# Layer-2 attention of a decoder on one core: the logarithm of the softmax sum is carried with the row maximum, and the mask is added by VectorE

## The chip, the cores and the metric

The kernel runs on one core of one Trainium2 chip. The metric is device time in microseconds (us) of one execution, and the median of the runs of a kernel stands for it.

## The reference, cut to what matters

The model is a decoder of four layers on four sequences of 512 rows and 512 columns, with a layer norm after each part. The change lies in layer 2, whose self attention and cross attention run as one stage of the kernel. Both have 16 heads of 32 columns and a causal mask:

```python
q = (x @ WQ_w.T + WQ_b).reshape(b, s, NH, HD).transpose(0, 2, 1, 3)
k = (x @ WK_w.T + WK_b).reshape(b, s, NH, HD).transpose(0, 2, 1, 3)
v = (x @ WV_w.T + WV_b).reshape(b, s, NH, HD).transpose(0, 2, 1, 3)
scores = jnp.einsum('bhqd,bhkd->bhqk', q, k) * (1.0 / math.sqrt(HD))
causal = jnp.triu(jnp.ones((s, s), dtype=bool), k=1)
scores = jnp.where(causal, -jnp.inf, scores)
attn = jax.nn.softmax(scores, axis=-1)
out = jnp.einsum('bhqk,bhkd->bhqd', attn, v)
out = out.transpose(0, 2, 1, 3).reshape(b, s, h)
return out @ WO_w.T + WO_b
```

The cross attention is the same without biases, with keys and values made from a context of 128 columns.

## The kernel before

The program has 11 stages. The function `l2_attn` (L2137) is the one of interest. It works on eight blocks of 512 rows: blocks 0 to 3 are the four sequences of the self attention, blocks 4 to 7 those of the cross attention, whose k and v products are a quarter as long. Its work is divided into ticks. `order()` (L2179) is a hand-written list of steps; each engine has its own function (`tensor`, `scalar`, `vector`, `gpsimd`, `loads` for the DMA queue of SP) that walks this one list in order and issues its own share of each step. So a step on an engine stands behind all earlier steps on that engine. A block has 16 ticks (called ticks 0 to 15, `u` in the code).

The softmax is computed transposed, in two passes over the scores:

- **first** (one tick: one tile of 128 queries, four heads). TensorE (PE) makes the scores of the four heads, queries on partitions, over the 128, 256, 384 or 512 keys seen so far (the width grows every four ticks of a block); for each head a product of an identity with a tile of -1e30 adds the causal mask onto the diagonal tile (L2326). VectorE (DVE) takes the negated row maximum of two heads at a time (L2432). Both products of a tick go into the pair of PSUM slots `S`.
- **maxparts, maxrows** (every fourth tick). DVE splits 16 maxima of each query into three bf16 parts (`split3`, L677), PE transposes them, DVE copies them out as `NM` (L2443).
- **second** (17 ticks after first; LAG). PE makes the scores again, keys on partitions, for one tile of keys and the 512, 384, 256 or 128 queries that see it (a width that shrinks from tick to tick, the widest at ticks 1, 5, 9 and 13), and adds the negated maxima by a product with `SEL`. ScalarE (ACT) takes the exponential of two heads at a time into `PT` (L2406), and GpSimd (POOL) clears what the mask hides (L2474, the "select").
- **pv** (two ticks later). PE multiplies `PT` by `V` for four heads, and by `ONE`, a tile of ones, which gives the sum of each query, broadcast over 32 rows (banks `OB` and `ZB`, one each).
- **over** (after the fourth pv of a group). DVE takes the reciprocal of the sums (L2448) and multiplies (L2451) into `OT`.
- **q, k, v, out** are the projections, one a tick at most ticks, each in two halves: "begins" comes before second, the rest after it. Their two PSUM banks `R` are shared with the transposes of x (**xt**), of the maxima, and with the router; ACT copies q, k, xt and, in the cross attention, v (L2385 to L2400), DVE the others. At ticks 6, 7, 14 and 15 of a block stands an **out**: POOL adds the bias (`XB`, L2480), DVE adds it to the product and takes the layer norm's statistics (L2459, L248, L250), and the tick after, the norm (L266).

`S.take` waits for the last reader of a slot. Both slots are taken ahead of the four products, and they alternate between first and second:

```python
s = [S.take("s1", n, j, by=((dve, "mx", n, j),)) for j in range(2)]   # L2321
s = [S.take("s2", n, j, by=((act, "p", n, j),)) for j in range(2)]    # L2338
```

So second cannot begin before DVE has reduced all of this tick's first, and the next first not before ACT has taken both exponentials.

Beside this work run the ternary weights of a later layer on DVE (L1925 to L1946), and from block 6 on the router of the next stage for each finished tile: a transpose and a copy by ACT (L2022), an exponential with an accumulator output (L2025), some 15 small DVE operations (L2036 to L2080), and eight scatters by POOL (L2133). After block 7's first ticks come 17 ticks with only second, pv and out, here called the drain.

Of the kernel before, what the change touches and what calls it, by code (L numbers as in the profile page):

```python
# [5 lines left out]
BF16 = mybir.dt.bfloat16  # L6
# [2130 lines left out]
def l2_attn(k):  # L2137
# [12 lines left out]
    PT = [k.alloc([4, 512]) for _ in range(4)]  # L2150
    NS = k.alloc([4, 32], BF16)
    NM = [k.alloc([512], BF16) for _ in range(2)]
    SEL, stg = k.alloc([4, P], BF16), k.alloc([4, P])
    mres, RZ, MX, ONE = k.alloc([16]), k.alloc([512]), k.alloc([2, 4, 4]), k.alloc([32])
# [4 lines left out]
    S, R, OB, ZB = k.banks(0, 2, 2), k.banks(4, 2), k.banks(6, 1), k.banks(7, 1)  # L2159
# [19 lines left out]
    def order():  # L2179
# [86 lines left out]
    def tensor():  # L2266
        part = ternary_pe(k, R)
        for what, n in order():
# [47 lines left out]
            elif what == "first":  # L2316
# [4 lines left out]
                s = [S.take("s1", n, j, by=((dve, "mx", n, j),)) for j in range(2)]  # L2321
                for g in range(4):
                    k.mm(s[g // 2][:, g % 2, 0:keys], QT[b % 2][heads[g], m, t4 * P:t4 * P + P], KT[b % 2][heads[g], m, 0:keys],
                         True, False)
                for g in range(4):
                    t = k.mm(s[g // 2][:, g % 2, keys - P:keys], k.idb, k.mq, False, True)  # L2326
# [19 lines left out]
            elif what == "pv":  # L2346
                m, kt = divmod(u, 4)
                _, q0 = seen(kt)
                if kt == 0:
                    ob = OB.take("o", n // 4, by=((dve, "ot", n // 4),))  # L2350
                    zb = ZB.take("z", n // 4, by=((dve, "rz", n // 4),))
                pe.wait_ge(pool, "pm", n)
                pe.wait_ge(act if b >= 4 else dve, "v", 4 * b + kt)
                pe.wait_ge(pool, "one")
                for g in range(4):
                    k.mm(ob[heads[g], q0:512], V[b % 2][:, kt, 32 * (4 * m + g):32 * (4 * m + g) + 32], PT[n % 4][:, g, 0:512 - q0],
                         kt == 0, kt == 3)
                for g in range(4):
                    t = k.mm(zb[heads[g], q0:512], ONE, PT[n % 4][:, g, 0:512 - q0], kt == 0, kt == 3)
# [16 lines left out]
    def scalar():  # L2376
        act.wait_ge(dma, "w_bq", 0)
        act.wait_ge(dma, "w_bk", 0)
        for what, n in order():
# [6 lines left out]
            elif what in ("q", "k"):  # L2386
# [3 lines left out]
                to = (QT if what == "q" else KT)[b % 2][:, m, :]  # L2390
                if b >= 4:
# [894 lines left out]
```

## Time and profile before

| | |
|---|---|
| median of three runs | 5159.9 us (5152.36 to 5162.22) |
| span of the profiled execution | 5166.4 us |
| PE, DVE, ACT, POOL busy in the span | 87%, 58%, 32%, 33% |
| mean granted clock of PE | 0.929 of full speed |
| the stage `l2_attn` | some 2395 to 3460 us of the span |

A float32 product is two matmul instructions (two passes) in the trace. The profile shows one execution, in microseconds from the start of its span. Busy time is the time in which an engine executes. A group of instructions of one line shows after the bar the idle time of its engine just before them, and what ended it. The granted clock is that of PE, as a share of 2.4 GHz; it has two levels, 1.00 and 0.50.

### The profile page before, as it was taken

To read this page: it belongs to the slowest core of one execution; us is meant where nothing else is said; L and a number is where in the kernel's file an instruction comes from. 1 tells how busy PE (TensorE), PEld (TensorE's weight loads), DVE (VectorE), ACT (ScalarE), POOL (GpSimd) and SP (SyncE) were. 2 spreads that over 40 slices of the span, in tenths; PEclk is the share of its full clock that TensorE was granted. 3 is DMA by queue.
4 is the path that set the end of the run, shared out by engine and by line. 5 is a ranking of instruction groups with operands and counts; after the bars stand their busy time and mean duration, and the time that the engine had idled before them with its cause. 6 is when DMAs were issued, how large, how long until landed. Compare 5 with 4: busy or idle time off the path is not lost.

```text
span 5166.4 us, 65665 instructions
## 1 busy us (share of the span) xinstructions
PE 4480.2 (87%) x22935; PEld 2378.7 (46%) x23000; DVE 3019.7 (58%) x5466; ACT 1678.7 (32%) x3306; POOL 1696.2 (33%) x1860
## 2 busy tenths in 40 slices
PE   7996888899999758787999888849999998898688
PEld 6773222244445544554333333325555554343466
DVE  5885777668877976884455565632333232555622
ACT  1112666522113315663222322202212121454422
POOL 1223222100116853552011113455555554111511
PEclk9997999999997678999999999869999999899899
DMA  4330000100000002000011110028999987200000
GB/s 140 99 92 12 2 2 2 63 26 1 0 1 1 1 16 107 1 1 29 31 28 60 32 48 18 18 62 216 238 235 239 217 208 152 89 1 17 3 15 19
DMA packets 154390, 327.67 MB, mean 63 GB/s; under 512 B 25841, under 2 KB 39665, under 8 KB 152498
## 3 DMA queue, kind: packets, MB, share of 16 engines
q1 hardware_dynamic: 106370, 222.50, 13.3%
q0 software_dynamic: 46976, 100.56, 10.0%
q8 instruction: 189, 3.10, 0.3%
q14 instruction: 135, 1.11, 0.1%
q10 hardware_dynamic: 720, 0.40, 0.0%
HBM read 377.91 MB, written 79.30 MB: 88 GB/s over the span
## 4 chain that ended last, share of the span: by engine, by line
PE 65%; DVE 17%; ACT 6%; issue 4%; POOL 4%; DMA 3%; another core or an unknown queue 0%; SPq 0%; DVEq 0%; ACTq 0%; POOLq 0%
PE ps L205 60%; PE ps L210 5%; DVE arena L867 2%; ACT arena L2406 2%; ACT arena L841 1%; DVE ps L1386 1%; DVE ps L1409 1%; DVE arena L2432 1%; DMA moe_y<-arena 1%; DVE arena L248 1%; ACT arena L834 1%; POOL moe_slots L2133 1%; ACT arena L1771 1%; DVE arena L1378 1%; DVE arena L2448 1%
## 5 line engine op out<-in xcount | busy, mean ns | idle before, releaser
L205 PE MATMUL ps<-arena 128*128 128x512 f32 (+19 forms) x18679 | 3929.8, 453 | 391.2 <-ACT arena L1786 54.1
L205 PEld LDWEIGHTS ps<-arena 128*128 128x128 f32 (+6 forms) x18744 | 1856.3, 165 | 2273.5 <-issue 1210.8
L210 PE MATMUL ps<-arena 128*128 128x128 f32 (+2 forms) x3232 | 419.6, 269 | 256.8 <-DVE arena L266 54.6
L210 PEld LDWEIGHTS ps<-arena 128*128 128x128 f32 (+2 forms) x3232 | 342.5, 139 | 426.2 <-issue 191.8
L2890 POOL DMA_INDIRECT moe_y<-arena x191 | 304.8, 1596 | 299.8 <-DVE arena L2859 238.9
L256 POOL TENSOR_SCALAR arena<-arena 128x1 f32<-128x1 f32 x160 | 52.5, 328 | 956.4 <-DVE arena L250 953.6
L2406 ACT ACTIVATE arena<-ps 128x1024 f32<-128x1024 f32 (+3 forms) x256 | 166.6, 703 | 582.9 <-PE ps L205 568.7
L867 DVE TENSOR_REDUCE arena<-ps 128x2 f32<-128x1024 f32 x256 | 303.9, 1219 | 86.5 <-PE ps L205 85.8
L2432 DVE TENSOR_REDUCE arena<-ps 128x2 f32<-128x256 f32 (+3 forms) x256 | 199.2, 820 | 261.2 <-PE ps L205 256.9
L2842 DVE SCALAR_TENSOR_TENSOR arena<-ps,arena 128x128 f32<-128x128 f32 x382 | 103.6, 313 | 411.1 <-ACT arena L2829 325.0
L841 ACT ACTIVATE arena<-ps 128x512 f32<-128x512 f32 x512 | 278.1, 598 | 129.3 <-PE ps L205 124.4
L2474 POOL TENSOR_SCALAR_AFFINE_SELECT arena<-arena 128x512 f32<-128x512 f32 x128 | 82.1, 642 | 709.3 <-ACT arena L2406 709.1
L2829 ACT ACTIVATE arena<-ps 128x192 f32<-128x192 f32 x191 | 63.5, 332 | 689.4 <-PE ps L205 664.4
L205 PE MATMUL ps<-r,r 128*128 128x512 f32 x1024 | 249.4, 406 | 26.2 <-DVE r L3135 24.8
L2859 DVE COPY arena<-ps 128x512 f32<-128x512 f32 x191 | 123.2, 687 | 221.5 <-PE ps L205 221.5
L205 PEld LDWEIGHTS ps<-r,r 128*128 128x128 f32 x1024 | 198.8, 195 | 75.4 <-DVE r L3135 26.5
L2883 POOL DMA_INDIRECT arena<-moe_x,arena x191 | 190.0, 995 | 124.4 <-PE ps L210 81.0
L1700 POOL TENSOR_TENSOR arena<-arena 128x1024 f32<-128x1024 f32 x64 | 164.5, 2590 | 161.7 <-DVE arena L1700 160.5
L353 DVE MAX8 arena<-arena 128x8 f32<-128x512 f32 x304 | 211.3, 695 | 10.5
L351 DVE MATCH_REPLACE8 arena<-arena 128x512 f32<-128x512 f32 x304 | 205.4, 676 | 0.0
L2619 ACT ACTIVATE arena<-ps,arena 128x128 f32<-128x128 f32 (+3 forms) x256 | 132.0, 526 | 127.1 <-DVE arena L2647 126.5
L2644 DVE TENSOR_REDUCE arena<-ps 128x2 f32<-128x256 f32 (+3 forms) x128 | 105.0, 820 | 103.5 <-PE ps L205 103.5
(310 smaller groups left out, 3957.1 us busy)
## 6 DMA issues: line engine op xcount, KB each, us to landing
arena<-in_L_ffn_gu SPq DMA_DIRECT2D x191, 768.0 KB
arena<-in_L_ffn_dn SPq DMA_DIRECT2D x191, 256.0 KB
arena<-in_L_ffn_dn SPq DMA_DIRECT2D x191, 128.0 KB
arena<-in_L_ffn_w SPq DMA_DIRECT2D x64, 256.0 KB
moe_y<-arena SPq DMA_DIRECT2D x34, 256.0 KB
arena<-in_L_ffn_w_gate SPq DMA_DIRECT2D x32, 256.0 KB
arena<-in_L_ffn_w_up SPq DMA_DIRECT2D x32, 256.0 KB
arena<-in_L_ffn_w_down SPq DMA_DIRECT2D x32, 256.0 KB
```

The source lines that it names most:

```text
L205: return self.nc.tensor.matmul(out, lhsT, rhs, start=start, stop=stop, skip_group_check=True)
L210: return self.nc.tensor.transpose(out, in_, ident[0:n, 0:n])
L351: nc.vector.match_replace(k.tw, k.tm8, k.tw if j else s, -3.0e38).then_inc(*(dve.done() if j else dve.done("tfree", n)))
L353: nc.vector.max(k.tm8, k.tw).then_inc(*dve.done())
L841: nc.scalar.activation(PT[v][:, t4].rearrange("p h n -> p (h n)"), S2.of("s2", i, j), ACT.Exp).then_inc(*act.done("p", i, j))
L867: nc.vector.tensor_reduce(MX[:, i % 2, 2 * j:2 * j + 2], S1.of("s1", i, j), AX.X, ALU.max, negate=True).then_inc(*dve.done("mx", i, j))
L1700: return f(o[:, :, 0 if op == ALU.add else 1, :], v[:, :, 0, :], v[:, :, 1, :], op)
L2406: nc.scalar.activation(PT[n % 4][:, 2 * j:2 * j + 2, 0:512 - q0], S.of("s2", n, j)[:, :, 0:512 - q0], ACT.Exp, scale=SC).then_inc(*act.don ...
L2432: nc.vector.tensor_reduce(MX[:, i % 2, 2 * j:2 * j + 2, m], S.of("s1", n, j)[:, :, 0:keys], AX.X, ALU.max, negate=True).then_inc(*dve.done ...
L2619: nc.scalar.activation(JK[g % 2][:, 0:keys], S.of("s", n, g // 2)[:, g % 2, 0:keys], ACT.Exp, bias=SM[:, i % 2, 0, h:h + 1], scale=SC, acc ...
L2883: nc.gpsimd.indirect_dma_start(XG[n % NX], None, XD, bass.IndirectOffsetOnAxis(ap=TT[:, n:n + 1].bitcast(U32), axis=0)).then_inc(rows_in[n ...
L2890: nc.gpsimd.indirect_dma_start(YD[n % 2], bass.IndirectOffsetOnAxis(ap=TT[:, n:n + 1].bitcast(U32), axis=0), YG[n % 4], None, compute_op=A ...
```

## The change

It is all in `l2_attn`.

- The factor of the scores (`SC`) is applied to q when ACT copies it (and once to its bias), no longer in the exponential of second.
- The mask products on PE go. Each head of a first gets a fused instruction on DVE instead: it adds a row `MASK` (zeros, then the diagonal tile) to the scores in PSUM, negates, writes the row to one of six buffers `SR` and puts the running minimum into `MX`.
- A new step, **sums**, in the same tick after second: ACT takes the exponential of each of the four rows with an accumulator output, so that `ZS` holds the sums, and once in four ticks the logarithm of 16 of them (`LZ`).
- **maxparts** waits for that logarithm and subtracts it from the negated maximum before the split. It moves from the fourth tick of a group to the next tick, and maxrows one tick further, behind pv.
- The exponentials of second are so normalized. The products with `ONE`, the bank `ZB` and the reciprocals go; over is a copy (the new L2470), and `OB` has two banks.

```diff
-    S, R, OB, ZB = k.banks(0, 2, 2), k.banks(4, 2), k.banks(6, 1), k.banks(7, 1)
+    S, R, OB = k.banks(0, 2, 2), k.banks(4, 2), k.banks(6, 2)
@@ order
-                if u % 4 == 3:
-                    yield "maxparts", t // 4
             if u % 4 == 0 and 0 < t <= 128:
-                yield "maxrows", t // 4 - 1
+                yield "maxparts", t // 4 - 1
...
+            if u % 4 == 1 and 4 < t < 130:
+                yield "maxrows", t // 4 - 1
...
+            if t < 128:
+                yield "sums", t
@@ tensor
-                s = [S.take("s1", n, j, by=((dve, "mx", n, j),)) for j in range(2)]
+                s = [S.take("s1", n, j, by=((dve, "tt", 4 * n + 2 * j + 1),)) for j in range(2)]
                 for g in range(4):
-                    k.mm(s[g // 2][:, g % 2, 0:keys], ...
-                         True, False)
-                for g in range(4):
-                    t = k.mm(s[g // 2][:, g % 2, keys - P:keys], k.idb, k.mq, False, True)
+                    t = k.mm(s[g // 2][:, g % 2, 0:keys], ...
+                             True, True)
...
-                for g in range(4):
-                    t = k.mm(zb[heads[g], q0:512], ONE, PT[n % 4][:, g, 0:512 - q0], kt == 0, kt == 3)
@@ scalar
+        nc.scalar.preload_act_table_set("natural_log_exp_and_others")
...
+            elif what == "sums":
+                i, m = divmod(n, 4)
+                keys, _ = seen(i)
+                act.wait_ge(act, "lz", i - 2)
+                for g in range(4):
+                    s = SR[(4 * n + g) % 6][:, 0:keys]
+                    act.wait_ge(dve, "tt", 4 * n + g)
+                    nc.scalar.activation(s, s, ACT.Exp, bias=MX[:, i % 2, g, m:m + 1], scale=-1.0, accum_out=ZS[:, i % 2, g, m:m + 1]
+                                         ).then_inc(*act.done("e", 4 * n + g))
+                if m == 3:
+                    act.wait_ge(act, "e", 4 * n + 3)
+                    act.wait_ge(dve, "ns", i - 2)
+                    nc.scalar.activation(LZ[:, i % 2], ZS[:, i % 2], ACT.Ln).then_inc(*act.done("lz", i))
@@ vector, first
-                for j in range(2):
-                    dve.wait_ge(pe, "s1", n, j)
-                    nc.vector.tensor_reduce(MX[:, i % 2, 2 * j:2 * j + 2, m], ..., AX.X, ALU.max, negate=True
+                for g in range(4):
+                    h = 4 * n + g
+                    dve.wait_ge(pe, "s1", n, g // 2)
+                    dve.wait_ge(act, "e", h - 6)
+                    nc.vector.tensor_tensor_reduce(SR[h % 6][:, 0:keys], S.of("s1", n, g // 2)[:, g % 2, 0:keys], MASK[:, 512 - keys:512],
+                                                   -1.0, 3.0e38, ALU.add, ALU.min, MX[:, i % 2, g, m:m + 1]).then_inc(*dve.done("tt", h))
@@ vector, maxparts and over
-                dve.wait_ge(dve, "mx", 4 * n + 3, 1)
+                dve.wait_ge(act, "lz", n)
                 dve.wait_ge(pe, "mr", n - 1)
+                nc.vector.tensor_tensor(nb, MX[:, n % 2], LZ[:, n % 2], ALU.subtract).then_inc(*dve.done("nb", n))
...
-                nc.vector.reciprocal(RZ, ZB.of("z", n)).then_inc(*dve.done("rz", n))
...
-                nc.vector.tensor_tensor(OT[b % 2][:, m, :], OB.of("o", n), RZ, ALU.mult).then_inc(*dve.done("ot", n))
+                nc.vector.tensor_copy(OT[b % 2][:, m, :], OB.of("o", n)).then_inc(*dve.done("ot", n))
```

On PE, ticks 4 and 5 of a block of the cross attention, before. The shape is that of the result: 128x256 x4 is first, 128x128 x4 behind it the mask, 32x384 and 32x256 are pv with V and with ONE, 128x128 x8 is second, 128x512 a short product, L210 the transposition of the maxima:

```order
L205 MATMUL ps<-arena 128x256 x4
L205 MATMUL ps<-arena 128x128 x4
L210 MATMUL ps<-arena 128x128
L205 MATMUL ps<-arena 32x384 x8
L205 MATMUL ps<-arena 128x128 x8
L205 MATMUL ps<-arena 128x512
L205 MATMUL ps<-arena 128x256 x4
L205 MATMUL ps<-arena 128x128 x4
L205 MATMUL ps<-arena 32x256 x8
```

and with the change:

```order
L205 MATMUL ps<-arena 128x256 x4
L205 MATMUL ps<-arena 32x384 x4
L205 MATMUL ps<-arena 128x128 x8
L205 MATMUL ps<-arena 128x512
L205 MATMUL ps<-arena 128x256 x4
L205 MATMUL ps<-arena 32x256 x4
L210 MATMUL ps<-arena 128x128
```

The four 128x128 of the mask behind first are gone, pv has four products instead of eight, and the transposition of the maxima (L210) has moved from ahead of the pv of tick 4 to behind the pv of tick 5.

On ACT, ticks 13 to 15 of a block of the self attention, before (L2406 is the exponential of second, L2394 the copy of q or k):

```order
L2406 ACTIVATE arena<-ps 128x1024 x2
L2394 ACTIVATE arena<-ps,arena 128x512
L2406 ACTIVATE arena<-ps 128x2x384 x2
L2406 ACTIVATE arena<-ps 128x2x256 x2
L2406 ACTIVATE arena<-ps 128x2x128 x2
L2394 ACTIVATE arena<-ps,arena 128x512
```

and with the change (L2408 and L2396 are the same, L2417 is sums, L2422 the logarithm):

```order
L2408 ACTIVATE arena<-ps 128x256 x2
L2417 ACTIVATE arena<-arena 128x512 x4
L2396 ACTIVATE arena<-ps,arena 128x512
L2408 ACTIVATE arena<-ps 128x1024 x2
L2417 ACTIVATE arena<-arena 128x512 x4
L2396 ACTIVATE arena<-ps,arena 128x512
L2408 ACTIVATE arena<-ps 128x768 x2
L2417 ACTIVATE arena<-arena 128x512 x4
```

The four sums stand between the exponentials of second and the copy of q or k.

On DVE, around an over and the next first (here of 256 keys), before:

```order
L2432 TENSOR_REDUCE arena<-ps 128x2 x2
L2448 RECIPROCAL arena<-ps 128x512
L2451 TENSOR_TENSOR arena<-ps,arena 128x512
L2432 TENSOR_REDUCE arena<-ps 128x2 x2
L680 CAST arena<-arena 128x4x4
L682 TENSOR_TENSOR arena<-arena 128x16
L684 CAST arena<-arena 128x4x4
```

and with the change (L2452 is the fused instruction, two rows of the program for each head: the main one and a read of the accumulator; L2470 is the copy of over, L2443 is v):

```order
L2452 ISA arena<-ps,arena 128x256
L2452 ISA arena 128x1
L2470 COPY arena<-ps 128x512
L2452 ISA arena<-ps,arena 128x256
L2452 ISA arena 128x1
L2452 ISA arena<-ps,arena 128x256
L2452 ISA arena 128x1
L2452 ISA arena<-ps,arena 128x256
L2452 ISA arena 128x1
L2452 ISA arena<-ps,arena 128x256
L2452 ISA arena 128x1
```

Two reductions have become four pairs, the reciprocal has gone, and maxparts (L680 and what follows) no longer stands between the firsts shown; it comes one tick later.

## Rows read from the trace of the kernel before

**Rows 1.** Blocks 1, 4, 7: busy us (instructions) of PE, PEld, DVE, ACT, POOL; PEclk, DMA, GB/s.
```profile
2489.00:2596.00 107.00, 99.66 (x695) 39.49 (x693) 50.84 (x79) 28.86 (x43) 9.39 (x15) 0.96 0.09 30
2835.00:2941.00 106.00, 92.38 (x740) 36.98 (x738) 58.79 (x94) 29.81 (x48) 18.45 (x29) 1.00 0.09 23
3160.00:3273.00 113.00, 89.79 (x713) 39.75 (x709) 67.97 (x152) 26.67 (x48) 40.51 (x51) 0.86 0.06 20
```

**Rows 2.** Groups by line and shape, 2395 to 3400: busy us, mean ns | idle before, releasers.
```profile
L2448 DVE RECIPROCAL arena<-ps 128x512 f32<-128x512 f32 x32 | 107.3, 3352 | 16.5 <-PE ps L205 16.5
...
L205 PEld LDWEIGHTS ps<-arena 32*128 32x128 f32 x2048 | 86.0, 191 | 244.3 <-ACT arena L2406 82.7 <-DVE arena L2432 72.8 <-issue 48.6
...
L2432 DVE TENSOR_REDUCE arena<-ps 128x2 f32<-128x1024 f32 x64 | 75.2, 1218 | 75.4 <-PE ps L205 75.4
...
L205 PE MATMUL ps<-arena 128*128 128x128 bf16 x512 | 52.5, 227 | 0.0
```

**Rows 3.** Timeline of PE, ACT and DVE, block 3, ticks 12 to 15: start, length.
```profile
2803.05 1.50 PE L205 MATMUL ps<-arena 128*32 128x384 f32 x16
...
2812.69 2.41 PE L205 MATMUL ps<-arena 32*128 32x512 f32 x14 [1.43 <-DVE arena L2432]
2816.15 1.14 PE L205 MATMUL ps<-arena 32*128 32x512 f32 x8 [1.05 <-ACT arena L2406]
...
2817.29 0.91 PE L205 MATMUL ps<-arena 128*128 128x128 bf16 x19
...
2814.07 1.94 ACT L2406 ACTIVATE arena<-ps 128x1024 f32<-128x1024 f32 x2 [4.57 <-PE ps L205]
...
2810.18 2.36 DVE L2432 TENSOR_REDUCE arena<-ps 128x2 f32<-128x1024 f32 x2 [4.12 <-PE ps L205]
...
2817.55 2.36 DVE L2432 TENSOR_REDUCE arena<-ps 128x2 f32<-128x1024 f32 x2 [4.42 <-PE ps L205]
...
2824.72 0.69 DVE L2459 TENSOR_TENSOR arena<-arena,ps 128x512 f32<-128x512 f32 x1 [0.82 <-POOL arena L2480]
...
2826.27 1.19 DVE L2432 TENSOR_REDUCE arena<-ps 128x2 f32<-128x1024 f32 x1
```

**Rows 4.** Timeline of DVE alone at 3345: three instructions that wait for nothing.
```profile
3345.15 0.69 DVE L2071 TENSOR_TENSOR arena<-arena 128x512 f32<-128x512 f32 x1
3345.76 0.17 DVE L2075 TENSOR_SCALAR arena<-arena 128x8 uint32<-128x8 f32 x1
3345.83 0.17 DVE L2076 COPY arena<-arena 128x8 f32<-128x8 f32 x1
```

**Rows 5.** Timeline of ACT, layer-3 attention: exp with a sum, the next; then a group (mean ns).
```profile
4505.09 0.68 ACT L2619 ACTIVATE arena<-ps,arena 128x512 f32<-128x512 f32 x1
...
4505.75 0.68 ACT L2619 ACTIVATE arena<-ps,arena 128x512 f32<-128x512 f32 x1
...
L2619 ACT ACTIVATE arena<-ps,arena 128x128 f32<-128x128 f32 x64 | 22.8, 366 | 27.4 <-DVE arena L2647 27.2
```

**Rows 6.** Timeline of ACT, then of DVE, block 6, tick 10.
```profile
3116.55 0.34 ACT L2025 ACTIVATE arena<-arena 128x64 f32<-128x64 f32 x1
...
3117.01 0.16 DVE L2041 RECIPROCAL arena<-arena 128x1 f32<-128x1 f32 x1 [0.68 <-ACT arena L2025]
```

**Rows 7.** Busy time in short stretches: block 4 ticks 1 to 5, then block 7.
```profile
2837.00:2863.00 26.00, 22.11 (x222) 9.05 (x220) 12.13 (x22) 10.39 (x16) 3.53 (x6) 1.00 0.20 52
3170.00:3190.00 20.00, 14.23 (x142) 7.57 (x143) 14.23 (x46) 6.50 (x15) 2.97 (x5) 0.94 0.01 1
3190.00:3200.00 10.00, 9.25 (x48) 3.80 (x46) 4.00 (x10) 1.91 (x3) 2.40 (x3) 0.50 0.02 2
```

**Rows 8.** The chain of waits in the drain: start, length, what.
```profile
3329.93 3.37 DVE arena L2448
...
3370.08 1.45 PE ps L205 x16
...
3371.55 3.37 DVE arena L2448
```

More of the change, by code:

```diff
@@ L2149, in l2_attn @@
     QT, KT, V, OT = ([k.alloc([4, 512]) for _ in range(2)] for _ in range(4))
-    PT = [k.alloc([4, 512]) for _ in range(4)]
+    PT = [k.alloc([4, 512 - P * kt]) for kt in range(4)]
     NS = k.alloc([4, 32], BF16)
     NM = [k.alloc([512], BF16) for _ in range(2)]
-    SEL, stg = k.alloc([4, P], BF16), k.alloc([4, P])
-    mres, RZ, MX, ONE = k.alloc([16]), k.alloc([512]), k.alloc([2, 4, 4]), k.alloc([32])
+    SEL, SR = k.alloc([4, P], BF16), [k.alloc([512]) for _ in range(6)]
+    stg = k.shaped(SR[5], [4, P])
+    MASK, mres, nb = k.alloc([512]), k.alloc([16]), k.alloc([4, 4])
+    MX, ZS, LZ = k.alloc([2, 4, 4]), k.alloc([2, 4, 4]), k.alloc([2, 4, 4])
     ternary_place(k)
@@ L2376, in scalar @@
     def scalar():
+        nc.scalar.preload_act_table_set("natural_log_exp_and_others")
         act.wait_ge(dma, "w_bq", 0)
         act.wait_ge(dma, "w_bk", 0)
+        nc.scalar.activation(BQ, BQ, ACT.Copy, scale=SC).then_inc(*act.done("bq"))
+        act.wait_ge(act, "bq")
         for what, n in order():
@@ L2390, in scalar @@
                 to = (QT if what == "q" else KT)[b % 2][:, m, :]
+                scale = SC if what == "q" else 1.0
                 if b >= 4:
-                    nc.scalar.activation(to, R.of(what, n), ACT.Copy).then_inc(*act.done(what, n))
+                    nc.scalar.activation(to, R.of(what, n), ACT.Copy, scale=scale).then_inc(*act.done(what, n))
                 else:
-                    nc.scalar.activation(to, R.of(what, n), ACT.Identity, bias=(BQ if what == "q" else BK)[:, m:m + 1]).then_inc(
-                        *act.done(what, n))
+                    nc.scalar.activation(to, R.of(what, n), ACT.Identity, bias=(BQ if what == "q" else BK)[:, m:m + 1], scale=scale
+                                         ).then_inc(*act.done(what, n))
             elif what == "v" and n >= NT:
@@ L2414, in vector @@
         dve.wait_ge(pool, "ns0")
+        nc.vector.tensor_copy(MASK[:, 3 * P:4 * P], k.mq).then_inc(*dve.done("mask"))
+        dve.wait_ge(pool, "mask0")
+        dve.wait_ge(dve, "mask")
         part = ternary_dve(k, R)
@@ L2428, in vector @@
                 keys, _ = seen(i)
-                for j in range(2):
-                    dve.wait_ge(pe, "s1", n, j)
-                    dve.wait_ge(dve, "ns", i - 2)
-                    nc.vector.tensor_reduce(MX[:, i % 2, 2 * j:2 * j + 2, m], S.of("s1", n, j)[:, :, 0:keys], AX.X, ALU.max, negate=True
-                                            ).then_inc(*dve.done("mx", n, j))
+                dve.wait_ge(dve, "ns", i - 2)
+                for g in range(4):
[4 more added lines that the diff above has]
+                                                   -1.0, 3.0e38, ALU.add, ALU.min, MX[:, i % 2, g, m:m + 1]).then_inc(*dve.done("tt", h))
             elif what == "maxparts":
-                dve.wait_ge(dve, "mx", 4 * n + 3, 1)
+                dve.wait_ge(act, "lz", n)
                 dve.wait_ge(pe, "mr", n - 1)
-                split3(k, ("ns", n), [NS[:, :, 4 * r:4 * r + 4] for r in range(3)], MX[:, n % 2],
+                nc.vector.tensor_tensor(nb, MX[:, n % 2], LZ[:, n % 2], ALU.subtract).then_inc(*dve.done("nb", n))
+                dve.wait_ge(dve, "nb", n)
+                split3(k, ("ns", n), [NS[:, :, 4 * r:4 * r + 4] for r in range(3)], nb,
                        mres.rearrange("p (a b) -> p a b", b=4))
@@ L2467, in gpsimd @@
         nc.gpsimd.memset(NS, 0.0).then_inc(*pool.done("ns0"))
-        nc.gpsimd.memset(ONE, 1.0).then_inc(*pool.done("one"))
+        nc.gpsimd.memset(MASK[:, 0:3 * P], 0.0).then_inc(*pool.done("mask0"))
         nc.gpsimd.memset(k.tones, 1.0).then_inc(*pool.done("tones"))
```

14 lines of the change are left out of this document (5 added, 9 removed).

## The prediction

> **What bounds the kernel now.** The change touches one stage, the layer-2 attention, from 2395 to about 3460 of a span of 5166.4 us. I read its stretches first: TensorE (PE) works 99.66 of the 107 us of block 1, 92.38 of the 106 of block 4 and 89.79 of the 113 of block 7 [rows 1]. So PE closes nearly every tick early in the stage and less of them later. The groups say who closes the rest: PE's weight loads for the scores sat idle 82.7 us for the exponentials (L2406) and 72.8 us for the reductions (L2432) [rows 2].
>
> The timeline of tick 13 of block 3 shows that ring, with every link in rows [rows 3]. The pair of reductions starts at 2810.18 and ends 2.36 us later; "second" begins at 2812.69, since both its banks are freed by that pair; the first exponential starts 1.38 us after it; two exponentials take 1.94; the next "first" begins at 2816.15, since both its banks are freed by them; and 1.40 us later the next reduction starts. 2.36 + 0.14 + 1.38 + 1.94 + 0.14 + 1.40 = 7.36 us, the whole tick. PE's load does not appear in it. In tick 14 the end is set by another chain, exponentials, select, XB on POOL, then layer norm on DVE, which starts at 2824.72 and lets the next reduction in at 2826.27 [rows 3].
>
> I walked the 128 starts of the reductions in this way and sorted the ticks. 38 are closed by PE's own load (twelve each in blocks 1 and 2, eight in block 3, two each in 4, 5 and 6), 66 by a chain like the two above, 16 belong to block 0 and 8 to places priced by themselves below.
>
> **What PE loses.** The 16 matmuls (eight products of two passes) of one "pv" of width 384 start at 2803.05 and take 1.50 us [rows 3]; half belong to ONE and go. Without the tail at the end I take 0.64 us for eight, and with the mean width of 320 columns 0.53. The four mask products: the second of them starts at 2817.29 and the reduction that waits for them at 2817.55 [rows 3], so I take 0.25 us (their busy time, 52.5 us in 512 [rows 2], would say 0.41). A tick closed by PE so loses at most 0.78 us. In half of them the cover ends earlier: at 512 keys the new reductions come too late, and at ticks 1, 5, 9 and 13 the exponentials of the widest key tile close the ring. Tick by tick that leaves 0.65 on average: 38 x 0.65 = **25 us less**.
>
> **What DVE gains and loses.** Two reductions of 1024 elements (mean 1218 ns [rows 2], 2.36 us for the pair [rows 3]) become four fused instructions of 512 elements, each with a read of its accumulator. No row shows one. The nearest: a TENSOR_TENSOR of 512 lasts 0.69 us and its neighbour starts 0.61 after it; a small one follows the next after 0.07 [rows 4]. For ACT the same pair of main instruction and accumulator read recurs every 0.66 us at 512 [rows 5], 0.57 of which is the main one. I take 0.61 + 0.08 = 0.69 per head, and 2.87 us for four with the last tail: 0.51 more than the pair, for any width, since only the fixed part grows. The lower bound is four at 0.61 with a free read, 2.52; the upper is four at full length with a full read, 4 x (0.69 + 0.17) = 3.44. The overlap in the rows speaks for the middle. In a ring the 0.51 stands against 0.25 from the mask: 0.26 a tick, and **66 x 0.26 = 17 us more**. The 32 reciprocals, 107.3 us [rows 2], fall away, but in most ticks they lie beside the XB chain or the exponentials and are worth nothing: in tick 14 the layer norm waited for POOL, not for them [rows 3]. In block 1, which has no "out", and in block 7 they show: 2.6 us less. OT in a second bank saves waits that are inside these terms.
>
> **What ACT gains.** 512 exponentials with a sum. At 0.66 us for 512 keys, and less for fewer as 0.68 falls to 0.366 us at 128 [rows 5], four take 2.65, 2.2, 1.8 or 1.35 us a tick, 256 us in all, to ACT's 29.81 in the 106 us of block 4 [rows 1]. They stand behind the exponentials of "second", so in a ring tick they run while PE does "first" and DVE works: from the end of the exponentials to the next "second" pass 0.14 + 1.15 + 2.87 + 0.14 = 4.3 us, against 2.65 + 0.6 for an eviction. They fit, and the ring of six SR buffers holds. What waits behind them is the eviction of q, k, v and xt, and in blocks 6 and 7 the router's exponential L2025. DVE waits for that at 3117.01 already (0.68 us, started on ACT at 3116.55), with the next reductions behind it [rows 6]. Now four sums come ahead: 2.2 us at ticks 9 and 10 of block 6 (tick 9 through the eviction of k, whose bank the router's transpose takes), 1.4 and 1.3 at ticks 1 and 2 of block 7, 1.4 at its tick 10. Sum **8.5 us more**. The logarithms are 32 of 16 elements, hidden, and the program still has one table load in the stage.
>
> **Block 0** has no "second": eleven ticks closed by PE lose the mask, **2.5 us less**. **The drain** after tick 127 has no reductions. Two reciprocals stand in the chain itself at 3.37 us each (3329.93, 3371.55 [rows 8]), the first partly beside ACT's work. Shorter "pv" (1.45 us before the last reciprocal [rows 8]), no wait for the only OB bank and no reciprocal give 2.1, 2.2 and 3.9 us at its three turns, and 0.5 at its start: **8.7 us less**. The run of scatters on POOL behind them is fixed and moves with them.
>
> **The clock.** Block 4 ran at a granted clock of 1.00, its ticks 1 to 5 with PE 22.11 of 26 us busy. Block 7 had PE 14.23 of 20 us busy and then 0.50 of the clock for ten us, PE's lower level of 1.2 GHz [rows 7]. The five ticks lose 5 x 0.78 us of PE's work and become slightly longer, 18.2 of 27.4 us or 66%, below those 71%. I expect one such fall in each of blocks 4 to 6. Ten us at half clock held 9.25 us of PE's work [rows 7], 4.6 more than at full clock, of which idle time can take about a third of ten; I leave 1.6 us each, **5 us more**.
>
> Sum: -25 + 17 - 2.6 + 8.5 - 2.5 - 8.7 + 5 = **-8 us**. It is made on an execution whose span, 5166.4 us, lies 6.5 above the median of the runs, 5159.9; as a difference it goes onto the median: **5152 us**.
>
> **Rivals.**
> *PE was the bound everywhere (faster).* Then the 66 ring ticks lose 0.65 as well: 104 x 0.65 + 2.5 + 2.6 + 8.7 - 8.5 = 73 less, 5087. For it: PE's busy share of 85 to 93%. Against it: the ring of 7.36 us that closes without PE's load [rows 3]. Chance 0.13.
>
> *The four fused instructions do not overlap (slower).* At 3.44 us instead of 2.87, "second" starts 0.57 later in the 66 ring ticks and in a dozen PE ticks of 512 keys: 78 x 0.57 = 44 more than my sum, 5196. It decides once four take over about 3.0. For it: one main instruction and one read of each is a form no row shows. Against: neighbours overlap by 0.08 [rows 4]. Chance 0.15. The Trainium skill, VectorE: DVE Perf Modes, "The DRAIN you can't avoid", says the next Vector instruction does not start until the pipe is empty, which would be this case; the trace does not agree, a successor starting at 0.61 of 0.69 us.
>
> *The fused instruction runs at half the rate (slower).* With a source in PSUM and one in SBUF and a running minimum beside the write, 512 elements would take about 1.22 us, as 1024 do in a reduction [rows 2]: 2.2 us more at 512, 1.3 at the mean, in about 100 ticks: 130 more, 5282. Against: TENSOR_TENSOR runs at full rate. Chance 0.03. The Trainium skill, Vector Engine (DVE) Microarchitecture Reference, "7. Points that are easy to get wrong", has halved throughput for this family with two non-bf16 SBUF sources, because no port is left for the accumulator; here one is in PSUM, and no row here shows either case.
>
> *The clock falls through blocks 4 to 7 (slower).* If a third of their some 430 us is at half clock, 14 times ten us at 1.6 us: 23, of which 5 are counted, so 18 more, 5170. Block 7's mean of 0.86 [rows 1] speaks for it, block 4's unbroken 1.00 with 87% busy against. Chance 0.12.
>
> *The change doesn't do what it says*: a table load for each logarithm and back. The program order has one, so 0.02.
>
> **How the numbers follow.** My case keeps 0.55 with a range of its own of 5132 to 5172 (bounds of the fused instruction near the middle, of the mask, and of the clock). A difference of 0.2%, 10 us, is about what can be told from none. Of the 0.55, 0.28 lie below 5150, 0.22 within, 0.05 above. Faster 0.28 + 0.13 = 0.41; same 0.22 + 0.04 of the clock's case = 0.26; slower 0.05 + 0.15 + 0.03 + 0.08 + 0.02 = 0.33. For eight in ten the range runs from 5100, which leaves out part of the first rival, to 5196, which takes in the second.
>
> **What would show it.** Right: ticks 2 to 4 and 8 of blocks 1 and 2 about 1 us shorter, ticks 13 to 15 of block 4 equal or longer, more idle time of PE's weight loads for the fused instructions than 72.8 us, four of them within 2.9 us at 512; two ticks of block 6 longer by 2 us; the drain shorter by 9; the clock below 1.00 somewhere in blocks 4 to 6. Wrong: four of them in over 3.2 us, or ring ticks that got shorter by more than 0.3 us, or PE idle for ACT's evictions in blocks 1 to 3.

## The result, and the profile after

The changed kernel takes 5136.4 us (median of seven runs, 5126.0 to 5142.25) against 5159.9 for the kernel before on the same chip. The ratio is 0.9964 with a 95% interval of 0.9955 to 0.9974, so the change saves 18.6 us (13 to 23); the two medians alone are 23.5 us apart. I forecast 8 us less, with "faster" as the likeliest of the three signs (0.41), and a range of 5100 to 5196. Below, one execution of e1 (7484 us) and one of e8 (13668 us), both at a far lower granted clock, do not enter the ratios.

The first line of the page of the changed kernel; its span was 5166.4 before:

```profile
PE 4411.3 (86%) x21464; PEld 2330.8 (45%) x21464; DVE 2939.4 (57%) x6235; ACT 1955.4 (38%) x4363; POOL 1697.5 (33%) x1860
```

The busy time in blocks 1, 4, 6 and 7, to be laid beside [rows 1] (columns as there: PE, PEld, DVE, ACT, POOL, the granted clock, DMA share, GB/s):

```profile
2487.00:2587.10 100.10, 87.78 (x532) 33.08 (x536) 43.65 (x175) 60.75 (x171) 9.57 (x15) 0.96 0.10 32
2812.70:2916.60 103.90, 85.65 (x553) 31.74 (x552) 49.17 (x191) 64.25 (x180) 18.74 (x29) 0.95 0.09 24
3019.30:3137.60 118.30, 93.93 (x576) 38.08 (x577) 56.90 (x226) 65.71 (x186) 23.68 (x35) 0.88 0.10 30
3137.60:3255.30 117.70, 87.66 (x533) 36.94 (x531) 58.71 (x252) 58.62 (x172) 40.88 (x52) 0.75 0.06 19
```

Block 1 went from 107 to 100.1 us and block 4 from 106 to 103.9, but block 7 from 113 to 117.7, at a clock of 0.75 instead of 0.86. ACT's busy time in block 4 went from 29.81 to 64.25. The groups by line and shape, from 2395 to 3400 (busy, mean ns, idle before and what ended it):

```profile
L2452 DVE CUSTOM_DVE_ANT_0 arena<-ps,arena 128x512 f32<-128x512 f32 x128 | 80.7, 687 | 69.9 <-PE ps L205 57.2 <-issue 12.4 <-ACT arena L2417 0.3
L2417 ACT ACTIVATE arena<-arena 128x512 f32<-128x512 f32 x128 | 90.5, 715 | 4.3 <-DVE arena L2452 4.3
L205 PEld LDWEIGHTS ps<-arena 32*128 32x128 f32 x2048 | 89.9, 199 | 281.1 <-DVE arena L2452 94.1 <-ACT arena L2408 70.5 <-DVE arena L2457 31.7
```

PE's weight loads for the scores now wait 94.1 us for DVE, where it was 72.8, and 70.5 for the exponentials, where it was 82.7 [rows 2]. Next, DVE alone in tick 12 of block 4, two of the four fused instructions at 512 keys and the last:

```profile
2883.80 0.69 DVE L2452 CUSTOM_DVE_ANT_0 arena<-ps,arena 128x512 f32<-128x512 f32 x1 [2.88 <-issue]
2884.42 0.08 DVE L2452 DVE_READ_ACCUMULATOR2_ANT arena<- 128x1 f32 x1
2884.42 0.68 DVE L2452 CUSTOM_DVE_ANT_0 arena<-ps,arena 128x512 f32<-128x512 f32 x1
...
2885.64 0.69 DVE L2452 CUSTOM_DVE_ANT_0 arena<-ps,arena 128x512 f32<-128x512 f32 x1
2886.25 0.08 DVE L2452 DVE_READ_ACCUMULATOR2_ANT arena<- 128x1 f32 x1
```

The next fused instruction starts 0.61 us after the last one, at the same moment as the read of the accumulator. So the read costs nothing, and four take 2885.64 + 0.69 - 2883.80 = 2.53 us. That was my lower bound, and only 0.17 more than the pair of reductions [rows 3].

**Block by block.** The profile of before was a long execution for its kernel, so a second one was taken (below). The stage starts with POOL's first memset, some 17 us ahead of block 0, and ends with the last scatter. A block or tick starts with its first reduction (or fused instruction); block 7 ends at the start of the last one.

| us | before | before, second | after |
|---|---|---|---|
| block 0 | 83.7 | 83.6 | 82.5 |
| blocks 1 to 5 | 560.3 | 560.4 | 532.3 |
| block 6 | 110.3 | 109.7 | 118.2 |
| block 7 | 113.0 | 106.8 | 117.7 |
| last reduction to the last OT | 102.7 | 99.4 | 90.6 |
| last reduction to the end | 185.9 | 178.0 | 172.5 |
| the stage | 1069.9 | 1055.0 | 1039.8 |

Against the second profile the stage lost 15 us: 1 in block 0, 28 in blocks 1 to 5 and 5.5 in the drain, while block 6 gave back 8.5 and block 7 10.9. In the blocks before 6 no tick differs by more than 0.1 us between the two profiles of before, nor by more than 0.03 between two of the changed kernel (e9 below), so single ticks can be compared. Where PE's clock falls to its lower level in a tick, that shows in it as well.

### The profile page after: what moved, and what is told of

The parts are those of the page before. It is cut to its first block and busy times, and to the rows that moved or that the text cites. A ratio compares the mean times of both kernels' runs of the same rounds, so it can differ in the third digit from the quotient of the medians.

```text
span 5138.1 us, 64665 instructions
## 1 busy us (share of the span) xinstructions
PE 4411.3 (86%) x21464; PEld 2330.8 (45%) x21464; DVE 2939.4 (57%) x6235; ACT 1955.4 (38%) x4363; POOL 1697.5 (33%) x1860
## 5 line engine op out<-in xcount | busy, mean ns | idle before, releaser
L205 PE MATMUL ps<-arena 128*128 128x512 f32 (+19 forms) x17208 | 3857.1, 464 | 427.6 <-ACT arena L1786 50.6
L205 PEld LDWEIGHTS ps<-arena 128*128 128x128 f32 (+7 forms) x17208 | 1806.0, 171 | 2273.2 <-issue 1128.7
L210 PE MATMUL ps<-arena 128*128 128x128 f32 (+2 forms) x3232 | 422.1, 270 | 261.0 <-DVE arena L266 57.1
L210 PEld LDWEIGHTS ps<-arena 128*128 128x128 f32 (+2 forms) x3232 | 344.0, 140 | 446.1 <-issue 204.6
L2452 DVE CUSTOM_DVE_ANT_0 arena<-ps,arena 128x512 f32<-128x512 f32 (+3 forms) x512 | 220.5, 487 | 243.7 <-PE ps L205 219.3
L2408 ACT ACTIVATE arena<-ps 128x1024 f32<-128x1024 f32 (+3 forms) x256 | 166.2, 701 | 363.9 <-PE ps L205 363.9
L2417 ACT ACTIVATE arena<-arena 128x512 f32<-128x512 f32 (+3 forms) x512 | 280.1, 556 | 20.4 <-DVE arena L2452 20.4
```

What stands on the lines that cost most here:

```text
L205: return self.nc.tensor.matmul(out, lhsT, rhs, start=start, stop=stop, skip_group_check=True)
L210: return self.nc.tensor.transpose(out, in_, ident[0:n, 0:n])
L2408: nc.scalar.activation(PT[n % 4][:, 2 * j:2 * j + 2, :], S.of("s2", n, j)[:, :, 0:512 - q0], ACT.Exp).then_inc(*act.done("p", n, j))
L2417: nc.scalar.activation(s, s, ACT.Exp, bias=MX[:, i % 2, g, m:m + 1], scale=-1.0, accum_out=ZS[:, i % 2, g, m:m + 1]).then_inc(*act.done("e ...
L2452: nc.vector.tensor_tensor_reduce(SR[h % 6][:, 0:keys], S.of("s1", n, g // 2)[:, g % 2, 0:keys], MASK[:, 512 - keys:512], -1.0, 3.0e38, ALU ...
```

## The experiments

All ratios are to the kernel before on the same chip, with 95% intervals. The change itself stands at 0.9964. The theory from the traces: PE's shorter load paid more than forecast, the fused form cost less, and the sums, which stand in ACT's queue ahead of the router's and of k's copy, took most of it back in blocks 6 and 7 (theory A). The rivals: the reciprocals were what paid, or blocks 6 and 7 grew for another reason, the clock above all. The first four runs price the parts one by one; each has one profile, and each ratio is good to 5 to 8 us either way.

**The mask products alone go** (e7). The first pass has no mask at all then:

```diff
-                    k.mm(s[g // 2][:, g % 2, 0:keys], QT..., KT..., True, False)
-                for g in range(4):
-                    t = k.mm(s[g // 2][:, g % 2, keys - P:keys], k.idb, k.mq, False, True)
+                    t = k.mm(s[g // 2][:, g % 2, 0:keys], QT..., KT..., True, True)
```

> The kernel before without the four mask products of each first, and no mask anywhere in the first pass (the row maximum then includes masked keys; the second pass is masked by the select as before). My prediction's term: 0.25 us in every tick but the layer norm ones, 104 ticks and block 0: 26 to 28 us less, ratio 0.9947. Theory from e3 (fused +0.17 in every tick, and e3 0.06 shorter in ring ticks, 0.33 in PE ticks): 0.23 in ring ticks, 0.34 in PE ticks: 28 us less, ratio 0.9945. Rival (the mask products are hidden, and e3 gained in another way): 5 us less or under, ratio above 0.999.

Measured: 5130.5 us, 0.9953 (0.9938 to 0.9968), so 24 us less (16 to 32). By its median this is more than the whole change saves, though the two intervals overlap.

**The DVE part alone** (e3): the same, and the pair of reductions becomes four fused instructions that add the mask. (The exponentials' buffers `PT` shrink to make room; waits are left out here.)

```diff
-                for j in range(2):
-                    nc.vector.tensor_reduce(MX[...], S.of("s1", n, j)[:, :, 0:keys], AX.X, ALU.max, negate=True)
+                for g in range(4):
+                    h = 4 * n + g
...
+                    nc.vector.tensor_tensor_reduce(SR[h % 4][:, 0:keys], S.of("s1", n, g // 2)[:, g % 2, 0:keys],
+                                                   MASK[:, 512 - keys:512], -1.0, 3.0e38, ALU.add, ALU.min, MX[...])
```

> The kernel before with the DVE part alone: the mask products go from PE, and four fused instructions add the mask and take the maximum; no sums, ONE products and reciprocals as before. The result is the same. My prediction's terms: fused +0.51 us a tick, mask -0.25, so ring ticks +0.26 and PE ticks -0.25: about +7 us, ratio 1.001. Theory from the trace after: four fused instructions take 2.53 us at 512 and 0.92 at 128 against 2.36 and 0.76 for the pair, +0.17 a tick, so with the mask's 0.25 every tick outside the layer norm ones is about 0.1 shorter: 5 to 15 us less, ratio 0.997 to 0.999. Rival: the mask products are 0.4 us each tick, 30 us less, ratio 0.994.

Measured: 5135.2 us, 0.9966 (0.9953 to 0.9979). Against e7 the fused form costs 0.0013, some 7 us, by the ratios, which is less than their intervals can tell apart; the ticks below show it more finely.

**The products with ONE alone go** (e6); the reciprocal is taken of the other bank, so DVE's work stays and the output is not the right one:

```diff
-                for g in range(4):
-                    t = k.mm(zb[heads[g], q0:512], ONE, PT[n % 4][:, g, 0:512 - q0], kt == 0, kt == 3)
...
-                nc.vector.reciprocal(RZ, ZB.of("z", n))
+                nc.vector.reciprocal(RZ, OB.of("o", n))
```

> The kernel before without the products with ONE (eight matmul instructions of each pv, 0.53 us on average by my prediction); the reciprocal is taken of the other bank, so that DVE's work stays and the output is not the reference's. My prediction's terms: 38 ticks that PE closes lose up to 0.53, about 17 us, and 2 in the drain: 19 less, ratio 0.9963. Theory from the traces: more ticks are closed by PE than I sorted so (8, 10, 12 of every block, 2 to 5 of blocks 1 to 3): from e3 to the run without sums the blocks 1 to 5 lose 23 us, so 25 us less here, ratio 0.995. Rival (clock falls eat it, or OB's second bank was what paid): under 12 us less, ratio above 0.9977.

Measured: 5135.4 us, 0.9961 (0.9947 to 0.9975), 20 us less. In blocks 1 to 5, 47 of 80 ticks became shorter by over 0.1 us each, 23.5 us together; 4.0 came back in five others, each 0.75 to 0.93 longer, and in each of the five PE's clock was at its lower level for a part of the tick.

Starts of the first reduction of ticks 8, 9 and 10 of block 4. First the second profile of before:

```profile
2880.12 1.82 DVE L2432 TENSOR_REDUCE arena<-ps 128x2 f32<-128x768 f32 x2 [0.45 <-PE ps L205]
...
2887.11 1.82 DVE L2432 TENSOR_REDUCE arena<-ps 128x2 f32<-128x768 f32 x2 [3.99 <-PE ps L205]
...
2893.73 0.96 DVE L2432 TENSOR_REDUCE arena<-ps 128x2 f32<-128x768 f32 x1 [4.20 <-PE ps L205]
```

Then the run without ONE:

```profile
2871.13 1.82 DVE L2429 TENSOR_REDUCE arena<-ps 128x2 f32<-128x768 f32 x2 [0.45 <-PE ps L205]
...
2877.47 1.82 DVE L2429 TENSOR_REDUCE arena<-ps 128x2 f32<-128x768 f32 x2 [3.34 <-PE ps L205]
...
2884.09 0.96 DVE L2429 TENSOR_REDUCE arena<-ps 128x2 f32<-128x768 f32 x1 [4.20 <-PE ps L205]
```

Tick 8 fell from 6.99 to 6.34 us and tick 9 stayed at 6.62. The same reading in the other runs gives a table that sorts ticks by what closes them:

| tick of block 4, us | before | no mask (e7) | fused (e3) | no ONE (e6) | after |
|---|---|---|---|---|---|
| 8 (PE's load) | 6.99 | 6.76 | 6.76 | 6.34 | 5.96 |
| 10 (PE's load) | 6.61 | 6.29 | 6.29 | 6.39 | 6.07 |
| 9 (ring) | 6.62 | 6.39 | 6.56 | 6.62 | 6.56 |
| 14 (layer norm chain) | 8.72 | 8.72 | 8.90 | 8.72 | 8.92 |

A tick that PE closes loses with the mask and with ONE, and does not feel the fused form. The ring tick loses 0.23 with the mask, gets 0.18 back with the fused form and does not feel ONE. The layer norm chain feels DVE alone.

**The reciprocals alone go** (e4): over is the copy of the change, ONE stays, and the output is not normalised.

> The kernel before with over as a copy: the 32 reciprocals (107.3 us of DVE) are left out, so the output is not normalised; the products with ONE stay. My prediction's terms: 2.6 us in blocks 1 and 7 and about 5 in the drain: 8 us less, ratio 0.9985. Rival (the reciprocals were what the change gained by): 20 us less or more, ratio 0.996 or below.

Measured: 5150.9 us, 0.9997 (0.9988 to 1.0006). 107 us of DVE's busy time are worth 1.5 us, with an interval that takes in no gain at all and ends at 6, below my 8. From the last reduction to the last OT it took 95.4 us instead of 99.4, as the chain in the drain says. Against the second profile of before, block 1 became 1.4 us shorter and block 2 1.6 longer; blocks 3 to 6 stayed within 1.2.

**The sums alone go** (e2), from the changed kernel: no exponentials with a sum, no logarithms, so that the output is not normalised.

> The changed kernel without the exponentials that give the sums and without their logarithms (the second scores carry the maximum alone, so the output is not normalised). It leaves out 512 + 32 ACT instructions, 280 us of ACT's busy time. Theory A: they cost what blocks 6 and 7 lost to them, about 22 us, and little elsewhere: 5114 us, ratio 0.992. Rival: they are hidden everywhere: within 5 us of the changed kernel, ratio 0.9964. Rival: they also hold up evictions in all blocks: over 40 us less, ratio under 0.989.

Measured: 5115.8 us, 0.9928 (0.9915 to 0.9941). So the sums cost 0.0036, some 19 us by the runs; the stage went from 1039.8 to 1018.8.

The parts add up: -24 (mask) + 7 (fused) - 20 (ONE) - 1.5 (reciprocals) + 19 (sums) = -20, against -18.6 for the whole. With 7 us of doubt in each, that shows that nothing large is missing, and no more.

**The sums ahead of second** (e1). Where they stood, tick 9 of block 6 of the changed kernel shows the queue (L2394 is the copy of k, L2022 the router's):

```profile
3073.11 1.94 ACT L2408 ACTIVATE arena<-ps 128x1024 f32<-128x1024 f32 x2 [2.73 <-PE ps L205]
...
3074.93 0.61 ACT L2417 ACTIVATE arena<-arena 128x384 f32<-128x384 f32 x1
...
3076.72 0.60 ACT L2417 ACTIVATE arena<-arena 128x384 f32<-128x384 f32 x1
...
3077.32 0.58 ACT L2394 ACTIVATE arena<-ps 128x512 f32<-128x512 f32 x1
...
3077.96 1.11 PE L210 MATMUL ps<-arena 128*128 128x128 f32 x4 [2.98 <-ACT arena L2394]
3079.00 3.40 PE L205 MATMUL ps<-arena 32*128 32x384 f32 x17
...
3080.70 0.56 DVE L2452 CUSTOM_DVE_ANT_0 arena<-ps,arena 128x384 f32<-128x384 f32 x1 [5.21 <-PE ps L205]
```

PE waits 2.98 us for the copy of k, which stands behind four sums (2.4 us; the first and the last are shown), then makes the router's transposes in that bank, and only then the next first. The tick takes 11.1 us. In the same tick of before, which takes 7.6, PE waits 0.61 us for that copy:

```profile
3108.75 0.65 PE L210 MATMUL ps<-arena 128*128 128x128 f32 x4 [0.61 <-ACT arena L2392]
```

The edit is one line moved in the order:

```diff
             if t < 128:
                 yield "first", t
+                yield "sums", t
...
-            if t < 128:
-                yield "sums", t
```

> The changed kernel with the step of sums moved: ACT takes them right behind first, ahead of second, in every tick. Theory A (queueing on ACT): in the changed kernel the sums stand behind the exponentials of second and hold up the eviction of k and the router's exponential of blocks 6 and 7, whose blocks take 118.2 and 117.7 us against 102.8 for block 5 (before: 110.3, 113.0 against 108.9). Ahead of second they run while DVE works on the fused instructions (a sum of 384 keys recurs every 0.6 us, a fused instruction every 0.48), so ACT is free again about 0.2 us after PE has the scores of second. Blocks 6 and 7 lose 14 and 6 us, the rest stays within 2 us: 20 us below the changed kernel, ratio to before about 0.9925. Rival B: blocks 6 and 7 are slower for another reason (the clock, or the layer norm chain): then this run stays within 5 us of the changed kernel. Rival C: the sums now delay the exponentials of second in every short tick (u 0 to 5 of blocks 4 to 7, 1.8 us from the first fused instruction to the exponential): 0.3 us in some 60 ticks, 15 us longer than the changed kernel.

Measured: 5116.1 us, 0.9929 (0.9916 to 0.9941). The stage took 1016.4 us, as good as without any sums. Block 6 fell from 118.2 to 106.7, block 7 from 117.7 to 112.5, and blocks 1 to 5 by 7.4 together; the drain did not gain. In the timeline of ACT in tick 12 of block 4 the sums run beside the fused instructions, which started at 2874.46:

```profile
2875.20 0.72 ACT L2416 ACTIVATE arena<-arena 128x512 f32<-128x512 f32 x1 [1.65 <-DVE arena L2451]
...
2877.33 0.70 ACT L2416 ACTIVATE arena<-arena 128x512 f32<-128x512 f32 x1
...
2878.03 0.63 ACT L2407 ACTIVATE arena<-ps 128x256 f32<-128x256 f32 x2
```

Theory A holds in the main: where the sums stand is worth as much as leaving them out. But a part of it came by way of the clock: PE's time at the lower level in block 6 fell from 27 to 10 us with the edit, and no run separates that from the waits. In block 7, where it stayed at 55 us, half of the growth over the second profile of before stayed too. Rival C shows, but small: tick 3 of blocks 4 to 6 became 0.19 longer and tick 11 of blocks 3 to 5 0.25, not 0.3 in 60 ticks.

**XB ahead of the select** (e8), on top of e1. In tick 14 of block 4 of e1, which starts at 2888.03, the layer norm (L2477) waits for XB on POOL (L2498) until 7.35 us into the tick:

```profile
2893.40 0.64 POOL L2492 TENSOR_SCALAR_AFFINE_SELECT arena<-arena 128x512 f32<-128x512 f32 x1 [5.97 <-ACT arena L2407]
...
2894.00 1.27 POOL L2498 TENSOR_TENSOR arena<-arena 128x512 f32<-128x512 f32 x1
...
2895.38 0.69 DVE L2477 TENSOR_TENSOR arena<-arena,ps 128x512 f32<-128x512 f32 x1 [4.21 <-POOL arena L2498]
```

```diff
-            elif what == "out":
-                if n < NT:
-                    nc.gpsimd.tensor_tensor(XB[n % 2], k.X[:, n, :], BO, ALU.add)
...
+            elif what == "out begins" and n < NT:
+                nc.gpsimd.tensor_tensor(XB[n % 2], k.X[:, n, :], BO, ALU.add)
```

> The first experiment (sums ahead of second) with POOL's addition of the bias (XB) moved ahead of the select, to the first half of out. My reading of ticks 6, 7, 14 and 15 of blocks 2 to 5: the chain exponentials, select, XB (1.28 us), layer norm closes them; in tick 14 of block 4 of the first experiment the product of out is ready at 2893.7 and the layer norm waits for XB until 2895.38. With XB ahead, 1.3 to 1.6 us in 16 ticks: 20 us less than the first experiment, 5096 us, ratio 0.989. Rival: PE (clock at half, or first behind out) closes these ticks directly behind: under 8 us less, ratio 0.9915 or above.

Measured: 5088.9 us, 0.9863 (0.9845 to 0.9881). Against e1, which ran on another chip, that is 27 us less by the medians, 34 by the ratios, and 22 in the stage (1016.4 to 994.4), where my 20 belong. The same tick of e8 starts at 2877.15:

```profile
2882.53 0.63 POOL L2492 TENSOR_SCALAR_AFFINE_SELECT arena<-arena 128x512 f32<-128x512 f32 x1 [4.75 <-ACT arena L2407]
2882.87 0.69 DVE L2477 TENSOR_TENSOR arena<-arena,ps 128x512 f32<-128x512 f32 x1 [2.59 <-PE ps L205]
2883.60 0.69 DVE L248 BATCH_NORM_STATS2 arena<-arena 128x6 f32<-128x512 f32 x1
```

The layer norm now waits for PE, and begins at 5.72 us of the tick. Ticks 6, 7, 14 and 15 of blocks 2 to 5 lost 1.2 to 1.65 us each. It beats both kernels, and no version below is faster than it beyond the noise.

**The clock.** A second profile of each kernel:

> The kernel before, unchanged, for a second profile of it. All theories: the ticks of blocks 0 to 5 repeat to 0.02 us except where transfers or the clock meddle (ticks 0, 6 and 7). The open question is block 7 and the tail behind the last reduction (113.0 and 185.9 us at a clock of 0.86 and 0.76 in the first profile, an execution 6.5 us above its median): if they come out 5 to 15 us shorter here, the profiled difference of 28 us in span overstates what the change gains.

> The changed kernel, unchanged, for a second profile of it. In the first, TensorE's granted clock was at its lower level for 58 us in block 7, against 31 and 14 us in the two profiles of the kernel before, and for 27 us in block 6 against 3. If the clock follows from the change, block 7 has 45 us or more at the lower level again and takes 115 to 120 us; if it was chance, under 35 us and under 112.

For the unchanged kernel the ratio was 0.9997 (0.9985 to 1.0008). Its block 7 took 106.7 us at a clock of 0.94, where [rows 1] has 113 at 0.86:

```profile
3156.10:3262.80 106.70, 83.64 (x711) 38.24 (x709) 67.33 (x151) 26.35 (x48) 40.51 (x51) 0.94 0.07 21
```

The second execution of the changed kernel gave block 7 at 117.7 us again, to the tenth, with half of it (61 us, worked out from the granted clock) at the lower level, and block 6 at 118.2 again; its ratio, from three runs, was 0.9948 (0.9932 to 0.9963). So in two profiles of each kernel the low clock of blocks 6 and 7 goes with the change. Then one bank for OB, and with the bank that this frees, extra work for PE in block 7 and the drain:

```diff
+    zb = k.bank(7)[:, 0, :]
...
+                for g in range(4) if n >= 93 else ():
+                    k.mm(zb[heads[g], q0:512], V[...], PT[kt][:, g, :], kt == 0, kt == 3)
```

> The run with XB ahead, with one bank for OB instead of two. My prediction put the second bank at nothing in the blocks and inside the 8.7 us of the drain. Theory: the copy of over stands right behind its last pv, so the wait for it is 0.8 us at the first pv of a group and mostly beside other work: within 5 us of the run with XB ahead, ratio 0.986 to 0.9875. Rival: the wait closes ticks in the PE-bound blocks: 20 us more, ratio 0.990.

> The run before it (one bank for OB), with four further products in each pv of the last 35 ticks (block 7 from its start, and the drain), a repetition of the pv into the free bank that nobody reads: PE does again there what the products with ONE cost it. Theory (the clock falls since PE lost work): time at the lower level in block 7 falls from 55 us to 35 or less, and block 7 comes out no longer, or up to 5 us shorter, than in the run with one bank (some 113 us). Rival (the clock falls for another reason, or its fall costs nothing since PE waits anyway): block 7 becomes longer, by 16 ticks of 0.3 us or more, 5 to 8 us.

Measured: one bank 5084.5 us, 0.9866 (0.9849 to 0.9882), so the second bank is not worth anything that shows (3 us in blocks 3 to 5 of the stage). With the fill 5087.4 us, 0.9873 (0.9857 to 0.9889). Block 7 of the run with one bank, and of the run with the fill:

```profile
3094.20:3208.00 113.80, 87.81 (x533) 36.53 (x531) 59.13 (x250) 61.25 (x174) 41.33 (x52) 0.73 0.06 20
```

```profile
3096.60:3203.20 106.60, 79.96 (x652) 35.03 (x653) 59.13 (x252) 61.13 (x174) 41.62 (x52) 0.94 0.07 21
```

With 119 more matmuls the block is 7.2 us shorter and PE busy for 8 us less, since the clock was 0.94 instead of 0.73. The time at the lower level fell from 61 to 14 us. The theory holds and its rival falls, by one profile of each. But the drain became 3 us longer, the stage gained 7, and the runs as a whole gained nothing: outside the stage that profile is 9 us longer, within the 4084 to 4101 us that the rest of the program takes from profile to profile. Whether the fill can be kept as a gain stays open.

## Why the prediction was right or wrong, point by point

The sign and the range held; the sum was 11 us too high. The first miss below took 22 us more out of it, the fourth put 10 back, and the clock of block 7 was in no term, so that the sum came this near is partly luck. The parts were right in kind; two of the largest had a wrong size.

- **The fused instructions: mis-sized.** The step was "I take 0.61 + 0.08 = 0.69 per head, and 2.87 us for four". Measured 0.61 per head and 2.53: the read that I priced at 0.08 costs nothing. So a ring tick changed by +0.17 - 0.25 and not by +0.51 - 0.25: in ticks 9 and 11 of block 4 by -0.06 and +0.04. Over my 66 ring ticks this makes -5 where I had +17. The bounds held, and the lower one was true.
- **The rival of no overlap** fell with it: 3.44 us against 2.53. For it I had quoted from the Trainium skill (VectorE: DVE Perf Modes, "The DRAIN you can't avoid") that the next instruction waits for an empty pipe. The trace shows a fused instruction and its accumulator read start each 0.61 us, with a length of 0.69, so that sentence does not hold for them. But I had quoted half: the same paragraph goes on to say that a next instruction that is not held starts earlier, and the trace agrees with that. The rival of half rate fell too, at 687 ns for 512 elements.
- **Sorting the ticks: too few for PE.** I had "two each in 4, 5 and 6". In block 4, ticks 3, 8, 10 and 12 lost 0.2 to 0.9 us without ONE (e6), and PE was not idle in the last three. In blocks 1 to 5, 47 ticks became shorter, where I counted 36. (My rival's "busy share of 85 to 93%" was misread too: 89.79 of 113 us in block 7 [rows 1] is 79%.) The sizes were right: 0.50 us a tick for ONE (I took 0.53), 0.23 for the mask in a ring tick (0.25).
- **The sums: mechanism right, size wrong.** They block ACT's queue where I said, but I priced tick 9 of block 6 at their own 2.2 us. It became 3.5 longer: PE's wait for the copy grew by 2.37 (0.61 to 2.98), close to my price, and the rest came in a tick with the clock at the lower level for 3.3 us, which it was not before. Tick 10 became 3.2 longer and ticks 11 and 12 1.6 and 2.6, all with the clock at the lower level for 3 us or more. In all the sums cost 19 us instead of 8.5. A sum recurs each 0.71 us at 512 and each 0.60 at 384, not at 0.66 and 0.55. And I had nothing wait for them in blocks 1 to 5. There e1 gained 7.4 us: 4.1 in ticks 8, 9 and 13 of block 1 and 2, 9 and 13 of block 2, at a clock of 1.00 in both runs. In tick 8 of block 1 and tick 2 of block 2 of the changed kernel PE waits for a copy on ACT, my own sign of "wrong":

```profile
2534.67 0.70 PE L205 MATMUL ps<-arena 128*128 128x512 f32 x1 [1.37 <-ACT arena L2386]
...
2603.15 0.70 PE L205 MATMUL ps<-arena 128*128 128x512 f32 x1 [1.15 <-ACT arena L2396]
```

  The other large gains (tick 0 of block 2, 7 of block 3, 7 and 13 of block 4, 13 of block 5) are in ticks where the changed kernel had the clock at the lower level and e1 had it less or not at all.
- **The reciprocals** were priced a little high: outside the drain they are worth next to nothing, and in it 4 us. **The drain**: 8.7 forecast, 8.8 measured to the last OT, though 5.5 to the last scatter: the tail of scatters, which I took as fixed, took 81.9 us instead of the second profile's 78.7, and 83.2 in the first. Why it varies stays open. **Block 0**: 2.5 forecast, 1.1 measured.
- **The clock: place wrong.** I saw falls in blocks 4 to 6, and the clock there was 0.95, 0.97 and 0.88, for 1.00, 0.98 and 0.98 before. What I did not count is block 7, where 14 to 31 us at the lower level became 58 to 61; e11 prices 48 us of that at over 7 us. My rival of a falling clock thus is partly true, and hidden under the gains.
- Of the signs: tick 3 of block 1 was 1.27 and tick 8 of block 2 1.03 shorter, but tick 2 of block 1 was unchanged, and tick 8 of block 1 was 0.3 and tick 2 of block 2 0.8 longer; e1 brought these two to 1.1 and 0.4 below the kernel before, so it was the sums that had hidden the gain. Ticks 13 to 15 of block 4 were 0.2 to 0.9 longer, as forecast, 13 and 15 with a fall of the clock in them.

The rival by which PE is the bound everywhere gave -73, with 8.5 for the sums in it. The run without sums (e2) comes to -37, where it would want -81, and tick 9 of block 4 does not change without ONE: the ring is real.

## What to carry to other kernels

Price a moved or added step by who stands behind it in its engine's queue, not by its own length: the sums cost 19 us in one place of the order and nothing that shows in another (e1 against e2). Busy time is no price either: 107 us of reciprocals gave 1.5, and 52.5 us of mask products on the engine that closes the ticks gave 24. Look for an operation that depends on nothing and stands behind a late one (XB behind the select): moving one was worth 22 us in the stage, more than the whole change.

## What the hardware did that I had not expected

- The read of DVE's accumulator (0.08 us) starts together with the next fused instruction and costs no time: 0.21, 0.35, 0.48 and 0.61 us from start to start at 128, 256, 384 and 512 elements, with a length of 0.29, 0.42, 0.55 and 0.69. At 512 elements that is the distance of two instructions without a read [rows 4].
- On ACT the pair with a sum costs more than an exponential without one: 0.39, 0.49, 0.60 and 0.71 us from start to start at the same four widths, where the exponentials of second, out of PSUM, recur each 0.49 us at 512 elements.
- Work that nobody needs made a block 7.2 us shorter, as the granted clock rose from 0.73 to 0.94 with it (e11). And taking work from PE can take the clock along: the time at the lower level (1.2 GHz) from the first reduction to 115 us behind the last, worked out from the granted clock, was 89 and 61 us in the two profiles of before, 75 without the mask products (e7), but 143 without those with ONE (e6), and 157 and 164 in those of after. What else sets it stays open: moving XB (e8), which takes no work away, has 130, where e1 has 150.
